# Two layers of attention and routed experts: one unrolled expert block per layer instead of two looped ones

## The diff under test

The two expert blocks of a layer become one, whose 78 tiles (39 for each half, where there were 40) are fully unrolled on every engine; the helper for the loops is gone. SyncE waits before tile 39 for the scatter of half 1, GpSimd does that scatter and then, once the stores of half 0 have landed, the gather of half 0. TensorE loads the registers of four tiles at every fourth tile, behind the gate and up matmuls, instead of five at the head of a turn. The zeroing of the slots, two transfers at step 4 of the first layer's attention, becomes ten transfers at steps 4 to 13; w_down, one transfer at step 8 with the other late weights, becomes four at steps 18 to 21, and the other late weights go at step 24.

```diff
-SLOT_TILES = 2 * H_TILES + EXPERTS
+SLOT_TILES = 2 * H_TILES + EXPERTS - 1
+ZERO_ROWS = 3
+ZERO_PARTS = (0, 3, 6, 9, 11, 13)
+ZEROS = HALVES * (len(ZERO_PARTS) - 1)
...
-def pipelined(engine, body, first, n, steps, unroll):
...
-    for t in range(first):
-        body(t, t % unroll)
-    with engine.Fori(0, (n - first) // unroll) as turn:
-        for u in range(unroll):
-            body(turn * unroll + (first + u), u)
-    for t in range(n, steps):
-        body(t, t % unroll)
...
-        rest = [(self.w_down[:, :], d["w_down"])]
-        rest += [(self.w_att[n][:, :], d[f"w_{n}"]) for n in self.w_att if n[0] == "b"]
+        DOWN = 4
+        DOWN_COLS = EXPERTS * CHUNKS * D // DOWN
+        rest = [(self.w_att[n][:, :], d[f"w_{n}"]) for n in self.w_att if n[0] == "b"]
...
                 sp.wait_ge(zeros_made, 1)
-                for h in range(HALVES):
-                    rows = self.x_slots[h].rearrange("(p c r) d -> p c (r d)", p=P, r=8)
-                    sp.dma_start(rows, self.y_rows[:, :].unsqueeze(1)
-                                 .to_broadcast((P, SLOT_TILES // 8, 8 * D))).then_inc(self.zeroed, 16)
-            if t == 8:
+            if 4 <= t < 4 + ZEROS:
+                h, i = divmod(t - 4, ZEROS // HALVES)
+                first, end = ZERO_PARTS[i:i + 2]
+                rows = self.x_slots[h].rearrange("(c p r) d -> p c (r d)", p=P, r=ZERO_ROWS)
+                sp.dma_start(rows[:, first:end, :], self.y_rows[:, 0:ZERO_ROWS * D].unsqueeze(1)
+                             .to_broadcast((P, end - first, ZERO_ROWS * D))).then_inc(self.zeroed, 16)
+            if 18 <= t < 18 + DOWN:
+                part = slice((t - 18) * DOWN_COLS, (t - 17) * DOWN_COLS)
+                sp.dma_start(self.w_down[:, part], d["w_down"][:, part]).then_inc(rest_loaded, 16)
+            if t == 24:
                 for to, src in rest:
                     sp.dma_start(to, src).then_inc(rest_loaded, 16)
...
-    def experts(self, tag, half, pool_job, routing=None):
+    def experts(self, tag, routing, scatter, gather):
...
-        N = SLOT_TILES
+        N = HALVES * SLOT_TILES
+        GROUP = 4
...
             @block.sync
             def _(sp):
-                def body(t, v):
...
+                for t in range(N + LATE):
+                    if t == SLOT_TILES:
+
+                        sp.wait_ge(self.scattered, 16 * 2 * H_TILES)
+                    if t < N:
                         at_least(sp, xT_done, t - LOADS + 1)
...
+            @block.gpsimd
+            def _(pool):
+                for n in range(H_TILES):
+                    scatter(pool, n)
+
+                for k in range(2):
+                    pool.wait_ge(stored[k], 16 * ((SLOT_TILES + 1 - k) // 2))
+                for n in range(H_TILES):
+                    gather(pool, n)
...
-                def body(t, v):
+                for t in range(N + 2):
                     one, two, three = stages(t)
-                    u = v % 2
-                    if v == 0:
-
-                        _, cols[0] = nc.values_load_multi_w_load_instructions(
-                            self.tile_cols[half][0:1, bass.ds(t, 5)], engines=[nc.tensor.engine],
-                            min_val=0, max_val=(EXPERTS - 1) * HIDDEN,
-                            skip_runtime_bounds_check_because="route() clamps them")
-
-                    e_new, e_old = cols[0][v + 1], cols[0][v]
+                    u = t % 2
...
                     if two:
 
                         i = t - 1
+                        e = cols[i // GROUP][i % GROUP]
...
                             for n, (a, b) in enumerate(((1, 0), (0, 1), (0, 0))):
                                 mm = pe.matmul(PS[:, bank + 1 - u, :], xT[1 - u][a],
-                                               w[b][:, bass.ds(e_new, HIDDEN)],
+                                               w[b][:, bass.ds(e, HIDDEN)],
                                                start=(n == 0), stop=(n == 2))
                             mm.then_inc(done, 1)
+                    if t % GROUP == 0 and t < N:
+
+                        if t <= SLOT_TILES < t + GROUP:
+                            pe.wait_ge(routing.finished, 1)
+                        _, cols[t // GROUP] = nc.values_load_multi_w_load_instructions(
+                            self.tile_cols[0:1, t:t + GROUP], engines=[nc.tensor.engine],
+                            min_val=0, max_val=(EXPERTS - 1) * HIDDEN,
+                            skip_runtime_bounds_check_because="route() clamps them")
                     if three:
...
-                pipelined(pe, body, 4, N, N + 2, 4)
...
-            k.experts(f"{layer}0", 0, all_tiles(k.scatter(f"{layer}1", 1, routing)), routing)
-            k.experts(f"{layer}1", 1, all_tiles(k.gather(f"{layer}0", 0, k.y_rows)))
+            k.experts(layer, routing, k.scatter(f"{layer}1", 1, routing), k.gather(f"{layer}0", 0, k.y_rows))
```

More of the change, by code:

```diff
@@ L71 @@
 NEWTON = 5
-AHEAD = 2
 MASKED = -100000.0
@@ L95, in at_least @@
         engine.wait_ge(semaphore, value)
-def pipelined(engine, body, first, n, steps, unroll):
-    assert first % unroll == 0 and (n - first) % unroll == 0
-    for t in range(first):
-        body(t, t % unroll)
-    with engine.Fori(0, (n - first) // unroll) as turn:
-        for u in range(unroll):
-            body(turn * unroll + (first + u), u)
-    for t in range(n, steps):
-        body(t, t % unroll)
 class Routing:
@@ L138, in __init__ @@
         self.e_cnt, self.e_a, self.e_b, self.e_c, self.e_base = eight
-        self.ints, self.cols_of = (k.tile_cols[half][:, AHEAD:AHEAD + n] for n in (EXPERTS, SLOT_TILES))
+        self.ints, self.cols_of = (k.tile_cols[:, half * SLOT_TILES:half * SLOT_TILES + n]
+                                   for n in (EXPERTS, SLOT_TILES))
         self.mine = slice(half * H_TILES, (half + 1) * H_TILES)
@@ L295, in __init__ @@
         self.gate = [sb(f"gate{i}", [P, TILES]) for i in range(2)]
-        self.tile_cols = [sb(f"tile_cols{h}", [P, SLOT_TILES + 2 * AHEAD + 2], I32) for h in range(HALVES)]
+        self.tile_cols = sb("tile_cols", [P, HALVES * SLOT_TILES + 2], I32)
         self.stats = {w: sb(f"stats_{w}", [P, PAIR, 6]) for w in "pf"}
@@ L359, in _ @@
                 pool.memset(self.eps[:, :], EPS)
-                for cols in self.tile_cols:
-                    pool.memset(cols[:, :], 0)
+                pool.memset(self.tile_cols[:, :], 0)
                 for i in range(2):
@@ L489, in load @@
             if t == STEPS - 1:
-                sp.wait_ge(rest_loaded, 16 * len(rest))
+                sp.wait_ge(rest_loaded, 16 * (DOWN + len(rest)))
         def split(pool, s):
@@ L1066, in body @@
                     if t == ROUTE_STEP and L == "a":
-                        dve.wait_ge(self.zeroed, 16 * HALVES)
+                        dve.wait_ge(self.zeroed, 16 * ZEROS)
                         dve.wait_ge(self.table_loaded, 16)
@@ L1135, in scatter @@
     def scatter(self, tag, half, routing=None):
-        scattered = self.sem(f"{tag}_scattered")
+        scattered = self.scattered = self.sem(f"{tag}_scattered")
         def step(pool, n):
@@ L1143, in step @@
             if n == 0 and tag == "a0":
-                pool.wait_ge(self.zeroed, 16 * HALVES)
+                pool.wait_ge(self.zeroed, 16 * ZEROS)
             t = half * H_TILES + n
@@ L1209, in experts, with slot_rows @@
         COUNT, TURNS = 3, (0, 1, 1, 2, 3, 4, 5, 5, 6, 7)
-        N = SLOT_TILES
+        N = HALVES * SLOT_TILES
+        GROUP = 4
         LATE = 4
-        slot_rows = lambda t: bass.ds(t * P, P)
-        x_slots, y_slots = self.x_slots[half], self.y_slots[half]
+        def slot_rows(slots, t):
+            half, i = divmod(t, SLOT_TILES)
+            return slots[half][i * P:(i + 1) * P, :]
         def stages(t):
-            if isinstance(t, int):
-                return t < N, 1 <= t <= N, t >= 2
-            return True, True, True
+            return t < N, 1 <= t <= N, t >= 2
         with nc.Block() as block:
@@ L1222, in _ @@
             def _(sp):
-                def body(t, v):
-                    if not (isinstance(t, int) and t >= N):
+                for t in range(N + LATE):
+                    if t == SLOT_TILES:
+                        sp.wait_ge(self.scattered, 16 * 2 * H_TILES)
+                    if t < N:
                         at_least(sp, xT_done, t - LOADS + 1)
-                        sp.dma_start(xs[v], x_slots[slot_rows(t), :]).then_inc(loaded[v], 16)
-                    if not (isinstance(t, int) and t < LATE):
+                        sp.dma_start(xs[t % LOADS], slot_rows(self.x_slots, t)).then_inc(loaded[t % LOADS], 16)
+                    if t >= LATE:
@@ L1228, in body @@
                         i = t - LATE
-                        k = (v - LATE) % 2
                         sp.wait_ge(y_ready, i + 1)
[L1231 to L1238, removed]
```

(56 more changed lines are left out.)

## What the kernel has to compute

```python
def _L0_ffn_ref(x, wg, bg, Wgate, Wup, Wdown):
    xf = x.reshape(-1, d)                      # 4096 tokens x 128
    logits = xf @ wg.T + bg                    # 8 experts
    vals, idx = jax.lax.top_k(logits, 2)
    weights = softmax(masked)                  # over the two that were picked
    for e in range(8):
        g = xf @ Wgate[e].T                    # 128 -> 512
        u = xf @ Wup[e].T
        h = g * jax.nn.sigmoid(g) * u
        out = out + h @ Wdown[e].T * weights[:, e:e + 1]
...
x = x + attn_a(layernorm(x))
x = x + ffn(layernorm(x))
x = x + attn_b(layernorm(x))                   # rotary, causal
x = x + ffn(layernorm(x))
```

## The kernel as it stood

| | |
|---|---|
| median of 3 runs | 1311.42 us (1310.39 to 1314.28) |
| the profiled execution's own time | 1307.08 us |
| its span | 1304.9 us |
| TensorE matmul busy | 1131.6 us, 87% of the span |
| VectorE busy | 795.6 us, 61% |
| GpSimd busy | 634.2 us, 49% |
| ScalarE busy | 570.2 us, 44% |
| mean granted TensorE clock | 0.943 of full speed |

### Profiler output for the unedited kernel

One profiled execution on the slowest core, in us unless ns is written; L12 is line 12 of the kernel. 1 busy time (PEld: TensorE's weight loads), 2 busy tenths in 40 slices (PEclk: granted clock), 3 DMA queues, 4 the chain that ended last, 5 costly groups with the idle time before them and its releaser, 6 DMA issues. The chain is left out here.

```text
span 1304.9 us, 27694 instructions
## 1 busy us (share of the span) xinstructions
PE 1131.6 (87%) x8357; PEld 883.2 (68%) x8396; DVE 795.6 (61%) x2142; ACT 570.2 (44%) x997; POOL 634.2 (49%) x1174
## 2 busy tenths in 40 slices
PE   4979998899589979997789999989995999899950
PEld 2657776576478868886457777766764788688840
DVE  4758889888465434453457777787754645354532
ACT  2546766566333323433145555545553333233420
POOL 5356653276136018810668885436650440388026
PEclk9979999999799999999689999999997999899975
DMA  5954433242012112211323333323310221122122
GB/s 169 330 182 146 141 118 107 73 135 76 13 57 88 44 45 67 68 42 30 111 84 114 110 98 96 104 74 93 121 40 19 73 74 42 46 72 64 44 68 78
DMA packets 136284, 116.15 MB, mean 89 GB/s; under 512 B 18560, under 2 KB 129920, under 8 KB 136064
## 3 DMA queue, kind: packets, MB, share of 16 engines
q1 hardware_dynamic: 128000, 98.20, 24.5%
q0 software_dynamic: 8192, 16.79, 4.3%
HBM read 63.54 MB, written 52.43 MB: 89 GB/s over the span
## 5 line engine op out<-in xcount | busy, mean ns | idle before, releaser
L970 DVE TENSOR_REDUCE row_max<-PS 128x2 f32<-128x512 f32 (+1 forms) x448 | 294.7, 686 | 27.2 <-PE PS L683 18.7
L955 ACT ACTIVATE scratch<-PS 128x1024 f32<-128x1024 f32 (+1 forms) x256 | 234.0, 916 | 87.2 <-PE PS L715 65.1
L1327 DVE TENSOR_TENSOR scratch<-PS,scratch 128x512 f32<-128x512 f32 x160 | 110.6, 691 | 195.7 <-PE PS L1280 191.2
L710 PE MATMUL PS<-q_shifted,k_heads 128*128 128x256 f32 x1024 | 208.0, 320 | 22.4 <-DVE q_shifted L1045 22.3
L1304 ACT ACTIVATE scratch<-PS 128x512 f32<-128x512 f32 x160 | 95.8, 599 | 284.0 <-PE PS L1269 284.0
L683 PE MATMUL PS<-k_heads,q_heads 128*128 128x512 f32 x448 | 196.0, 474 | 0.0
L710 PEld LDWEIGHTS PS<-q_shifted,k_heads 128*128 128x128 f32 x1024 | 158.6, 195 | 34.1 <-DVE q_shifted L1045 28.5
L1288 PEld LDWEIGHTS PS<-w_down,scratch 128*128 128x128 f32 x1280 | 167.8, 192 | 17.7 <-issue 3.9
L1147 POOL DMA_INDIRECT x_slots<-work,slot x128 | 125.2, 979 | 104.5 <-DVE gate L259 70.6
L1288 PE MATMUL PS<-w_down,scratch 128*128 x1280 | 169.2, 275 | 3.0 <-ACT scratch L1304 3.0
L1166 POOL DMA_INDIRECT y_rows<-y_slots,slot x96 | 94.3, 982 | 156.2 <-POOLq L1220 130.2
(11 more groups left out here) (155 smaller groups left out, 1911.3 us busy)
## 6 DMA issues: line engine op xcount, KB each, us to landing
q_heads<-q_rows SPq DMA_DIRECT2D x64, 256.0 KB, 2.6
k_heads<-k_rows SPq DMA_DIRECT2D x256, 64.0 KB, 2.3
scratch<-x_slots SPq DMA_DIRECT2D x160, 64.0 KB, 1.8
y_slots<-scratch SPq DMA_DIRECT2D x160, 64.0 KB, 1.6
q_rows<-qk_hi SPq DMA_DIRECT2D x32, 256.0 KB, 2.4
k_rows<-qk_hi SPq DMA_DIRECT2D x32, 256.0 KB, 2.7
x_slots<-y_rows SPq DMA_DIRECT2D x2, 2560.0 KB, 12.9
q_rows<-qk_lo SPq DMA_DIRECT2D x32, 128.0 KB, 3.2
```

What stands on the lines that cost most here:

```text
L710: mm = pe.matmul(out[:, at:at + S], self.k_heads[:, s % RING, j, k * P:(k + 1) * P], self.q_shifted[g % 2][:, :], start=(k == 0), stop=(k ...
L955: act.activation(probs[g % 2][:, 2 * part:2 * part + 2, left:2 * S], PS[:, KEYS_BANK + 2 * part:KEYS_BANK + 2 * part + 2, left:2 * S], ACT ...
L970: dve.tensor_reduce(self.row_max[g % 2][:, q, heads[0]:heads[-1] + 1, SHIFT_ROW:SHIFT_ROW + 1], out, AX.X, ALU.max).then_inc(max_ready, 1)
L1327: dve.tensor_tensor(hid[1 - u], PS[:, UP_BANK + 1 - u, :], sg[1 - u], ALU.mult)\
```

## A guess before measuring

The prediction took TensorE to set the pace in the expert stages, at 2.92 us a tile, so time in its queue is paid in full; gains of 23, 16, 12 and 8 us sum to 59 us, giving 1252 us, range 1240 to 1273.

## On the chip

The edit saved 4.6% of the run time.

The changed kernel takes 1250.2 us (median of 4 runs, 1248.23 to 1251.94) against 1310.91 us for the kernel before beside it: a ratio of 0.9535, 95% interval 0.9509 to 0.9561. The profiled span falls from 1304.9 to 1250.1 us, by 54.8 us.

What follows compares the result with a forecast made beforehand.

Steps and rivals of the forecast that it cites:

- one block for both halves: Expert stages: joining the halves removes draining, block change, wait for first slot rows and slow restart; 11.7 us, twice: 23 us.
- the 0.48 us of every fourth tile: TensorE's expert loop: register load at a turn's head makes a tile 3.40 us, not 2.92; 19 us, 16 counted as hidden.
- four tiles fewer: Expert stages: one tile less for each half and layer, four times 2.92 us, or 12 us.
- the stall in the first attention: Early first attention: TensorE stands 7.5 us for GpSimd, held by late w_gate; spreading zeros and w_down gains 8 us with restart.
- The seam: Between half 0 and half 1: 20.47 us pass where three steady tiles take 8.76; 11.7 us lost, counted whole, twice.
- GpSimd's scatter and gather fit beside 78 tiles: Joined expert block: GpSimd's scatter and gather run beside the tiles, so nothing was added for them.
- The strongest way to lose: Expert stages: straight code leaves the 0.48 us gap at every tile, 56 us; ends near 1340 us; chance of slower 0.03.

## Review

### Why the prediction was right, and where a step was not

The forecast was 1252 us, a gain of 59 us; measured are 1250.2 us, a gain of 60.7 us between the medians and of 54.8 us between the spans of the two profiled executions. The main cause is in the expert stages, which gave 50.6 of those 54.8 us. It has three parts: TensorE no longer drains and restarts between the halves, no longer stands at the head of every turn of its loop, and works on four tiles fewer. Each has nearly the size that was forecast.

| what | forecast | gone between the two profiled executions | with that alone changed (span) |
|---|---|---|---|
| one block for both halves | 23 us | 12.0 + 11.0 = 23.0 us | 19.0 us (the same straight code in two blocks against one) |
| the 0.48 us of every fourth tile | 16 us | 32 tiles, 0.51 each: 16.4 us | 18.2 us (the kernel before with only TensorE's loop written out) |
| four tiles fewer | 12 us | 4 x 2.90 = 11.6 us | not tried |
| the stall in the first attention | 8 us | 4.2 us (at the first expert tile) | |

The four parts make 55.2 us. The rest nearly cancels: the first tiles of the first layer took 2.5 us longer at a lower granted clock, and many other tiles were shorter by up to 0.1 us, 2.2 us together.

**The seam was read rightly.** The step was that draining, the wait for the first slot rows and the slow restart are paid in full at each end of a block. In the kernel before, the four tile distances across the seam (by the loads of w_gate_lo) were 11.65, 4.53, 4.28 and 3.11 us, 12.0 more than four of 2.90; in the second layer 11.0 more; in the changed kernel nothing. With the straight code in two blocks again, 9.0 and 8.9 us came back and the kernel took 1271.28 us. What did not come back is the restart, which takes between one and three slow tiles: in the kernel before with TensorE's loop written out the seam cost 9.1 us in the first layer and 11.1 in the second. That GpSimd's scatter and gather fit beside 78 tiles held too: the first tile of half 1, which waits for that scatter, follows after 2.90 us, and the stretches behind the two expert stages are as long as before (388.9 and 52.8 us).

**The fourth tile: the right size, the wrong reason.** The step was that the register load costs 0.48 us because of its place at the head of a turn (a turn is four tiles), and that it hides behind the six longer gate and up matmuls. With the load put back at the head in straight code the kernel took 1247.21 us and every fourth tile 2.90 us: in straight code the place is worth nothing. What cost was the whole turn of TensorE's loop. That the term came out is luck: moving the load gained nothing, and the same change unrolled the loop. Its sequencer in the kernel before, between 423.3 and 427.2 us (shortest, median and longest ns, first to last start us):

```profile
L104 PEldq ALU_OP  x1: 32/32/32, 424.9 to 424.9; - x1
L104 PEldq COMPARE_BRANCH  x1: 215/215/215, 425.0 to 425.0; - x1
L104 PEldq FUSED_REGOPS  x1: 68/68/68, 425.3 to 425.3; - x1
```

and the load behind them:

```profile
L1249 PEldq TENSOR_LOAD <-tile_cols x1: 585/585/585, 425.4 to 425.4; - x1
```

while the timeline of TensorE itself has

```profile
425.01 1.05 PE L1288 MATMUL PS<-w_down,scratch 128*128 x8
...
426.30 0.14 PEld L1263 LDWEIGHTS PS<-consts,scratch 128*128 128x128 f32 x1 [0.43 <-issue]
```

The sequencer reached the turn at 424.9, about 1.1 us before the last down matmul ended (425.01 + 1.05 = 426.06), and needed 1.4 us from there to the next weight load at 426.30. Between two tiles inside a turn that load starts while the last down matmul still runs (at 429.20 us, the matmul ending at 429.47); here the weight loads stood idle for 0.43 us before it, and the trace names no releaser but "issue", which is time in which the engine waited for nothing that the profile shows. Two runs confirm it from both sides. TensorE's loop alone written out, with the 0.58 us load still at the head, brought the kernel before from 1308.74 to 1289.88 us. Straight code with four single loads at the head, 1.4 us in all and no branch, went the other way, to 1274.12 us, with 3.5 us for every fourth tile. So the load of 0.58 us is not dear in itself, and a branch is not needed; what costs is the sum, where it exceeds the sequencer's lead over the matmuls. A branch without a load was not run.

**The strongest way to lose did not happen.** It was that straight code leaves the gap at every tile. From the seventh tile on, the tiles stand at 2.90 us in both layers, one of the first layer at 3.25. The Trainium skill, Runtime: NRT & Kernel Launch, section "Instruction fetch mechanics", says that the sequencer streams straight code with the cost of the fetch mostly hidden, while a taken branch to a target outside the pages it holds stalls until that is fetched. The trace agrees with the first half, with 2.90 us a tile. Whether the branch here met such a page no run shows.

**The stall in the first attention was half given back.** The step was that the zeros and w_down, spread over steps, release most of a stall of 7.5 us and its restart, 8 us. At that place 11.3 us were gained, more than forecast. But the change kept 13 small late weights in one step, only later, at step 24, and 5.5 us were lost there; 4.2 us were left at the first expert tile (the profiled execution had begun its attention 1.1 us later). The new stall is one of issue order. 13 transfers of 0.43 us hold SyncE's queue for 6.2 us, the next piece of expert weights is issued behind them, GpSimd waits for it 5.45 us in its program order, and the rows that TensorE needs come after that. With the late weights issued one a step, that stall vanished. The old stall was not made by the late weights alone: with the zeros in two transfers again 6.7 us of it returned, with w_down and the late weights back at step 8, 8.4 us. The zeros delay the piece of w_gate issued behind them: GpSimd waited 11.2 us for it with the zeros in two transfers, and not at all in the changed kernel. Whether the load on the DMAs does this or the order in the queue was not isolated.

Removing that stall gained little: 1.4 of the 5.5 us were left at the end of the attention, and with 1246.31 us and a ratio of 0.9534 the time can't be told from the changed kernel's 0.9535. The rest was lost again in two of the steps in which VectorE does the routing, at a granted clock of 0.55 to 0.77 there, where the changed kernel has one such stretch and not two. What lowered the clock was not tried.

### What to carry to other kernels

An "issue" wait in front of an engine that sets the pace can mean that its sequencer came too late: add up branch, register arithmetic and register loads between two instructions of the engine, and compare the sum with how far ahead of the matmuls the sequencer stood. Here, with a lead of about 1.1 us, loads of 0.33 and 0.58 us were free, and 1.4 us of loads or of a loop's turn cost about half a microsecond. Blocks that end in a drain cost TensorE the drain, the first loads and slow tiles, here 9 to 12 us each time, so join them where the data allow it. When a large transfer is split to free a queue, look for the many small ones in the same queue too: here 13 issues ahead of the awaited transfer held it back by 6.2 us, and moving the burst moved its stall.

### What the runs showed of the hardware

- A compare-and-branch took TensorE's sequencer 215 ns at the median in the kernel before (83 to 242), ScalarE's 45, VectorE's 56 and SyncE's 45. The Trainium skill, Advanced Engine Details and Errata, section "Control Flow Timing", gives about 108 ns; the measurement decides, and it differs by engine.
- A register load from a fixed address in SBUF took 0.33 us for four values and 0.30 us for one: four single loads cost 1.2 us where one of four cost 0.33. The five values of the kernel before took 0.58 us, with TensorE's loop written out too, where they cost the tile nothing; why five take so much longer than four no run shows.
- The second expert tile of the first layer took 6.2 us in the changed kernel and 4.1 us with the load at the head. The granted clock from 350 to 355 us was 0.50 (1.2 GHz) in the one and 1.00 (2.4 GHz) in the other, after nearly the same idle time before it (4.8, then 3.8 and 3.6 us). Profiled executions land on either side, and it is worth 2.6 us in the first eight tiles.
